# Moving 14 of 128 compares from ScalarE to VectorE in a graph-attention kernel on eight cores

## The chip, the cores and the metric

The kernel runs on one Trainium2 chip, on 8 cores, each of which works on one of the 8 graphs of the batch and shares nothing with the others. The metric is device time in microseconds of the slowest core.

## The reference

One layer of graph attention with a residual and layer norms. Per graph: 2048 nodes, 256 features, 4 heads of 64; the adjacency holds 0 or 1 here, so one of five edge types occurs. Cut to what is computed:

```python
h = einsum('bnd,hde->bhne', x, W)
e_src = einsum('bhne,he->bhn', h, a_src[:, 0])
e_dst = einsum('bhne,he->bhn', h, a_dst[:, 0])
weight = leaky_relu(e_src[..., :, None] + e_dst[..., None, :], 0.01)
weight = where(adj == 0, -1e9, weight)
dst = einsum('bhij,bhje->bhie', softmax(weight), h) + bias
out = layernorm_per_head(relu(dst) + h) * gamma + beta
x = layernorm(x + heads_side_by_side(out))
```

## The kernel before, in words

The exponential of a leaky ReLU of a sum falls apart into products of row and column factors, one pair for a positive sum and one for a negative sum. So the kernel never makes the 2048 x 2048 weights. It compares scores to find the sign of each sum, masks the edges with that sign, and lets TensorE sum the scaled features over the masked edges.

The work is cut into 8 units: `n = 4 * half + head`, so units 0 to 3 are the heads of the first 1024 rows and units 4 to 7 those of the second 1024. A unit has four groups (`q` = 0 to 3; "second group" is q = 1, "fourth group" is q = 3), and a group has four chunks (`c`) of 128 columns. That makes 8 x 4 x 4 = 128 compares.

A group passes through three engines. ScalarE compares (L405): one ACTIVATE per chunk, Relu of the row scores `sB` plus a column score times 2^100, written as one-byte values into `Us[q]`, 4 bytes apart, since the four chunks of a group are interleaved. VectorE makes the masks with bitwise operations on 32-bit words: `Gm` (L635), the edges with a positive sum, and `Lm` (L639), those without; heads named in `WHOLE_HEADS` (head 1, units 1 and 5) need `Gm` alone. TensorE then runs 128 matmuls per group (L555 to L559; L548 to L552 for a whole head), and 8 more (L562) in a unit's last group.

Semaphores hold this together. `u_done` tells VectorE that ScalarE has finished a group. `gl_done` tells TensorE that masks are ready, and ScalarE that a `Us` buffer is free again (ScalarE may be four groups ahead). `used` tells VectorE that TensorE has used up one of 4 mask slots, and that a unit's sums stand in PSUM. `acc_free` gives PSUM back. SP loads the row scores `sB` of units 4 to 7 when the compares that read the buffer are done.

The order on VectorE is written by hand: for units 1 to 7, `compare(n, q)` and `masks(n, q)` group by group, and between them the sums of the unit before (`unit`, L653 to L665, in units 1 to 5 behind the third group's masks, in units 6 and 7 behind the second's), the head statistics (L684 to L692), their factors (L698) and looks at the edges (L644). VectorE's `compare` returns at once where `DVE_SHARE[n][q]` is 0, as it is everywhere before the change. In unit 7 VectorE waits for GpSimd's `head_apply` (L343 to L346) ahead of its output statistics (L703), then come the masks of the second group. ScalarE's last four compares stand behind the square root (L412) of unit 7's third-group step, which waits for VectorE's last head statistics. Behind the last group come sums, norms and stores on VectorE and ScalarE.

Of the kernel before, what the change touches and what calls it, by code (L numbers as in the profile page):

```python
# [34 lines left out]
WARM_BEATS = 80  # L35


DVE_SHARE = [(0, 0, 0, 0)] * 8
WHOLE_HEADS = (1,)
FEATURE_ORDER = list(range(8, 16)) + list(range(8))  # L40
MASK_SLOTS = 4
# [23 lines left out]
def wait(eng, sem, value):  # L65

    if value > 0:
        eng.wait_ge(sem, value)
# [9 lines left out]
def fast_pass(nc, flag, y_out, x, x_cols, adj_cols, w_rows, w_cols, a_cols, bias, gamma, beta, out):  # L78
# [21 lines left out]
    with ctx:  # L100
# [143 lines left out]

        cmp_count = [sum(sum(c > 0 for c in DVE_SHARE[m]) for m in range(n)) for n in range(UNITS + 1)]
        ln_index = {(half, h0): half * 2 + i for half in range(HALVES) for i, (h0, _) in enumerate(LN_HEADS[half])}
# [134 lines left out]
        def _(act):  # L381
# [11 lines left out]
            def compare(n, q):  # L393
# [9 lines left out]
                wait(act, gl_done, k - 3)  # L403
                for c in range(4 - DVE_SHARE[n][q]):
                    last = nc.scalar.activation(Us[q][:, :, c], sB[:, h, :], ACT.Relu,  # L405
# [168 lines left out]
        def _(dve):  # L574
# [36 lines left out]
            def compare(n, q):  # L611

                h = n % H
                if DVE_SHARE[n][q] == 0:
                    return
                if n < 2:
                    dve.wait_ge(sB_set, 2 * n + 2)
                else:
                    dve.wait_ge(sB_in[n], 16)
                for c in range(4 - DVE_SHARE[n][q], 4):  # L620
                    last = V.tensor_scalar(Us[q][:, :, c], sB[:, h, :], dneg[:, h, 4 * q + c:4 * q + c + 1],
# [646 lines left out]
```

## Time and profile before

| what | value |
|---|---|
| median of 3 runs | 257.15 us (255.17 to 259.84) |
| span of the profiled execution, slowest core | 257.9 us (cores: 251.0 to 257.9) |
| busy on that core: PE, DVE, ACT, POOL | 207.5, 174.9, 188.8, 123.4 us |
| ScalarE's compares, L405 | 128, 172.5 us busy |
| VectorE's masks, L635 and L639 | 32 and 24, 44.3 and 39.6 us busy |
| chain that ended last | PE 63%, DVE 16%, POOL 8%, issue 7% |

The page gives no other time for the profiled execution than its span. Busy time of PE overlaps itself, since matmuls are pipelined. Idle time of an engine costs only where something that ends last waits for it. In the rows PE is TensorE, DVE is VectorE, ACT is ScalarE, POOL is GpSimd.

### The profile page before, as it was taken

The numbers are of one execution on the slowest core, as the hardware profiler recorded it, in microseconds if no ns is written. First come the engines' busy times: TensorE is split into PE (matmuls) and PEld (weight loads), VectorE is DVE, ScalarE is ACT, GpSimd is POOL, SyncE is SP. The second block draws the span as 40 slices with busy tenths as digits, with TensorE's granted clock in tenths as the row PEclk, the third lists the DMA queues.
The fourth block names the chain that finished last, engine by engine and source line by source line (L and its number), as shares of the span: only waits on it lengthen the run. The fifth ranks groups of instructions, "written<-read, shape, count | busy, mean of one in ns | idle before, by whom it ended". The sixth has DMA issues, their size and how long they took to land.

```text
span 257.9 us, 9562 instructions; the slowest of 8 cores (251.0 to 257.9 us)
## 1 busy us (share of the span) xinstructions
PE 207.5 (80%) x4370; PEld 197.4 (77%) x4370; DVE 174.9 (68%) x373; ACT 188.8 (73%) x171; POOL 123.4 (48%) x112
## 2 busy tenths in 40 slices
PE   8999899579585199999999999999996993768000
PEld 8698658568575199999999999999996993758000
DVE  1224876999121475589999899794389949857880
ACT  2499099999994576945999999999999910446400
POOL 1060026989999999998000980000006999370000
PEclk9957888866778668888888888889998897797855
DMA  6969999999999960000200000000000000002222
GB/s 129 267 55 75 73 87 81 116 106 113 111 72 150 260 183 10 3 3 3 86 3 5 4 5 3 3 5 3 3 3 3 3 5 1 3 3 81 84 81 94
DMA packets 7967, 15.30 MB, mean 59 GB/s; under 512 B 624, under 2 KB 5488, under 8 KB 7920
## 3 DMA queue, kind: packets, MB, share of 16 engines
q0 software_dynamic: 1152, 4.19, 20.7%
q1 hardware_dynamic: 6624, 10.16, 16.6%
q8 instruction: 36, 0.59, 1.0%
q10 hardware_dynamic: 144, 0.26, 0.4%
q14 instruction: 11, 0.09, 0.1%
HBM read 25.04 MB, written 2.16 MB: 105 GB/s over the span
## 4 chain that ended last, share of the span: by engine, by line
PE 63%; DVE 16%; POOL 8%; issue 7%; ACT 2%; DVEq 0%; POOLq 0%
PE acc L557 7%; PE acc L555 7%; PE acc L556 7%; PE acc L559 7%; PE acc L549 7%; PE acc L548 6%; PE acc L492 6%; PE acc L552 3%; PE acc L551 3%; PE acc L473 3%; PE acc L457 2%; DVE Lm L639 2%; ACT Us L405 2%; PE acc L481 2%; DVE st L703 2%
## 5 line engine op out<-in xcount | busy, mean ns | idle before, releaser
L405 ACT ACTIVATE Us<-sB,dpos 128x1024 fp8e4<-128x1024 f32 x128 | 172.5, 1589 | 17.2 <-DVE Lm L639 10.7
L555 PE MATMUL acc<-Xh,Gm 128*128 128x65 f16 x768 | 114.2, 205 | 13.0 <-DVE Lm L639 10.4
L557 PE MATMUL acc<-Xh,Lm 128*128 128x65 f16 x768 | 114.1, 205 | 3.7 <-issue 3.6
L556 PE MATMUL acc<-Xh,Gm 128*128 128x65 f16 x768 | 114.1, 206 | 2.9 <-issue 2.9
L559 PE MATMUL acc<-Xh,Lm 128*128 128x65 f16 x768 | 114.1, 206 | 0.0
L555 PEld LDWEIGHTS acc<-Xh,Gm 128*128 128x128 fp8e4 x768 | 81.2, 106 | 13.6 <-DVE Lm L639 10.9
L557 PEld LDWEIGHTS acc<-Xh,Lm 128*128 128x128 fp8e4 x768 | 81.1, 106 | 5.6 <-issue 5.6
L559 PEld LDWEIGHTS acc<-Xh,Lm 128*128 128x128 fp8e4 x768 | 81.0, 105 | 1.5 <-issue 1.5
L556 PEld LDWEIGHTS acc<-Xh,Gm 128*128 128x128 fp8e4 x768 | 80.7, 105 | 0.2 <-issue 0.2
L549 PE MATMUL acc<-Xh,Gm 128*128 128x130 f16 x256 | 51.3, 237 | 8.3 <-issue 8.3
L635 DVE TENSOR_TENSOR Gm<-Us,Mt 128x1024 uint32<-128x1024 uint32 x32 | 44.3, 1387 | 19.5 <-ACT Us L405 10.6
L548 PE MATMUL acc<-Xh,Gm 128*128 128x130 f16 x256 | 51.1, 231 | 0.0
L551 PE MATMUL acc<-Xw,Mt 128*128 128x65 f16 x256 | 50.3, 204 | 0.0
L552 PE MATMUL acc<-Xw,Mt 128*128 128x65 f16 x256 | 50.1, 202 | 0.0
L343 POOL TENSOR_TENSOR hx<-hx,lnM 128x512 f32<-128x512 f32 x7 | 10.0, 1423 | 65.5 <-DVE rs L698 65.2
L639 DVE SCALAR_TENSOR_TENSOR Lm<-Us,Mt 128x1024 uint32<-128x1024 uint32 x24 | 39.6, 1651 | 0.0
L322 POOL TENSOR_TENSOR Tt<-hx,Bx 128x520 f32<-128x520 f32 (+1 forms) x20 | 23.2, 1158 | 22.7 <-DVE Bx L812 19.1
L549 PEld LDWEIGHTS acc<-Xh,Gm 128*128 128x128 fp8e4 x256 | 26.0, 102 | 8.5 <-issue 8.5
L551 PEld LDWEIGHTS acc<-Xw,Mt 128*128 128x128 fp8e4 x256 | 27.3, 107 | 0.0
L552 PEld LDWEIGHTS acc<-Xw,Mt 128*128 128x128 fp8e4 x256 | 27.2, 106 | 0.0
L548 PEld LDWEIGHTS acc<-Xh,Gm 128*128 128x128 fp8e4 x256 | 26.4, 103 | 0.0
L324 POOL TENSOR_TENSOR Xh<-Tt,Xh 128x520 f16<-128x520 f32 (+1 forms) x18 | 21.1, 1170 | 1.5
(129 smaller groups left out, 282.0 us busy)
## 6 DMA issues: line engine op xcount, KB each, us to landing
Mt<-adj_cols POOLq DMA_DIRECT2D x8, 512.0 KB, 26.6
sB<-score_rows SPq DMA_DIRECT2D x6, 512.0 KB, 14.8
xT<-x_cols SPq DMA_DIRECT2D x4, 512.0 KB, 9.0
xT<-x SPq DMA_DIRECT2D x2, 1024.0 KB, 46.5
out<-xT SPq DMA_DIRECT2D x1, 1024.0 KB, 4.5
out<-xT SPq DMA_DIRECT2D x1, 512.0 KB, 2.9
out<-xT SPq DMA_DIRECT2D x2, 256.0 KB, 2.2
wc<-w_cols ACTq DMA_DIRECT2D x1, 256.0 KB, 3.3
```

The source lines that it names most:

```text
L322: chain(G.tensor_tensor(t, hx[:, ts, h, :], factors, ALU.mult))
L405: last = nc.scalar.activation(Us[q][:, :, c], sB[:, h, :], ACT.Relu, bias=dpos[:, h, 4 * q + c:4 * q + c + 1], scale=BIG, saturate=False)
L548: nc.tensor.matmul(to[:, 0:2 * E1], upper, v[:, 0:2 * E1], start=first, stop=False, skip_group_check=True)
L549: nc.tensor.matmul(to[:, 0:2 * E1], upper, v[:, 2 * E1:4 * E1], start=False, stop=False, skip_group_check=True)
L551: nc.tensor.matmul(to[:, E1:2 * E1], edges, w[:, 0:E1], start=False, stop=False, skip_group_check=True)
L552: last = nc.tensor.matmul(to[:, E1:2 * E1], edges, w[:, E1:2 * E1], start=False, stop=(q == Q - 1 and c == 3), skip_group_check=True)
L555: nc.tensor.matmul(to[:, 0:E1], upper, v[:, 0:E1], start=first, stop=False, skip_group_check=True)
L556: nc.tensor.matmul(to[:, 0:E1], upper, v[:, E1:2 * E1], start=False, stop=False, skip_group_check=True)
L557: nc.tensor.matmul(to[:, E1:2 * E1], lower, v[:, 2 * E1:3 * E1], start=False, stop=False, skip_group_check=True)
L559: last = nc.tensor.matmul(to[:, E1:2 * E1], lower, v[:, 3 * E1:4 * E1], start=False, stop=(q == Q - 1 and c == 3), skip_group_check=True)
L635: last = V.tensor_tensor(mask_words(Gm, k), u, edge_words(m), ALU.bitwise_and)
L639: V.scalar_tensor_tensor(mask_words(Lm, k), u, 0xFFFFFFFF, edge_words(m), ALU.bitwise_xor, ALU.bitwise_and).then_inc(gl_done, 1)
```

## The change

In units 1 to 7, the second and fourth groups give their last chunk (`c` = 3) to VectorE: ScalarE makes three compares there instead of four, and VectorE makes one, a tensor-scalar is-greater-than of `sB` with the negated column score as a scalar per partition, ahead of the masks of the same group in its own order. Units 0 and the first and third groups stay as they are. VectorE's compare adds a wait on `sB_in` (units 2 to 7) or `sB_set` (unit 1), and `masks` and SP's loads then wait for the compare count `v_cmp` too.

```diff
-DVE_SHARE = [(0, 0, 0, 0)] * 8
+DVE_SHARE = [(0, 0, 0, 0)] + [(0, 1, 0, 1)] * 7
```

The lines that this switches on, unchanged themselves:

```python
for c in range(4 - DVE_SHARE[n][q], 4):
    last = V.tensor_scalar(Us[q][:, :, c], sB[:, h, :], dneg[:, h, 4 * q + c:4 * q + c + 1],
                           None, ALU.is_gt, saturate=False)
last.then_inc(v_cmp, 1)
```

## Rows read from the trace of the kernel before

**Rows 1.** Spans and mean granted TensorE clock of the cores.
```profile
core 0: 255.3 us, clock 0.817
...
core 2: 252.2 us, clock 0.896
...
core 6: 257.9 us, clock 0.800
core 7: 254.2 us, clock 0.796
```

**Rows 2.** Busy tenths in 40 slices of the span (6.4 us each), core 6.
```profile
PE   8999899579585199999999999999996993768000
...
DVE  1224876999121475589999899794389949857880
```

**Rows 3.** Windows, core 6: PE, PEld, DVE, ACT, POOL busy, PE clock, DMA.
```profile
120.00:162.00 42.00, 42.00 (x1236) 42.00 (x1233) 39.70 (x73) 41.74 (x33) 13.27 (x10) 0.81 0.05 16
...
168.00:187.00 19.00, 19.00 (x424) 19.00 (x421) 10.89 (x14) 19.00 (x17) 0.00 (x0) 0.96 0.01 3
```

**Rows 4.** Timeline, core 6, TensorE: the last matmul of unit 4 (start, duration).
```profile
163.66 0.20 PE L562 MATMUL acc<-hs,ones 128*128 128x65 bf16 x1
```

**Rows 5.** Timeline, core 6, VectorE: masks of unit 4's third and fourth groups.
```profile
142.97 1.91 DVE L635 TENSOR_TENSOR Gm<-Us,Mt 128x1024 uint32<-128x1024 uint32 x1 [1.51 <-ACT Us L405]
...
156.20 1.22 DVE L639 SCALAR_TENSOR_TENSOR Lm<-Us,Mt 128x1024 uint32<-128x1024 uint32 x1
```

**Rows 6.** Timeline, core 7, VectorE: masks of units 2 to 4.
```profile
109.61 1.65 DVE L639 SCALAR_TENSOR_TENSOR Lm<-Us,Mt 128x1024 uint32<-128x1024 uint32 x1
...
121.00 2.30 DVE L635 TENSOR_TENSOR Gm<-Us,Mt 128x1024 uint32<-128x1024 uint32 x1
...
132.72 1.22 DVE L635 TENSOR_TENSOR Gm<-Us,Mt 128x1024 uint32<-128x1024 uint32 x1
...
140.96 1.17 DVE L635 TENSOR_TENSOR Gm<-Us,Mt 128x1024 uint32<-128x1024 uint32 x1
...
154.14 2.11 DVE L639 SCALAR_TENSOR_TENSOR Lm<-Us,Mt 128x1024 uint32<-128x1024 uint32 x1
```

**Rows 7.** Timeline, core 7, TensorE: start of unit 4's fourth group.
```profile
156.31 0.21 PE L555 MATMUL acc<-Xh,Gm 128*128 128x65 f16 x1 [3.14 <-DVE Lm L639]
```

**Rows 8.** Windows, core 0, TensorE: busy, clock, DMA share, GB/s.
```profile
150.00:156.00 6.00, 2.77 (x71) 0.70 0.01 3
156.00:162.00 6.00, 6.00 (x126) 0.57 0.01 3
```

**Rows 9.** Timeline, core 6, ScalarE: compares from unit 4's second group on.
```profile
131.95 43.15 ACT L405 ACTIVATE Us<-sB,dpos 128x1024 fp8e4<-128x1024 f32 x32
```

**Rows 10.** Timeline, core 6, past unit 5: VectorE, then ScalarE.
```profile
187.87 0.70 DVE L653 TENSOR_TENSOR low<-acc,rowf 128x520 f32<-128x520 f32 x1 [4.74 <-PE acc L562]
...
209.82 2.71 DVE L703 BATCH_NORM_STATS2 st<-xT 128x6 f32<-128x256 f32 x8 [3.33 <-POOL xT L346]
...
228.46 1.23 DVE L635 TENSOR_TENSOR Gm<-Us,Mt 128x1024 uint32<-128x1024 uint32 x1 [3.43 <-ACT Us L405]
...
222.89 5.46 ACT L405 ACTIVATE Us<-sB,dpos 128x1024 fp8e4<-128x1024 f32 x4
```

**Rows 11.** Groups by form, core 6 (busy us, mean ns, idle); last, one mask's timeline row.
```profile
L754 DVE TENSOR_SCALAR seen<-seen 128x1024 uint32<-128x1024 uint32 x1 | 0.7, 693 | 0.0
...
L389 ACT ACTIVATE Gm<-xT 128x512 f32<-128x512 f32 x8 | 4.9, 619 | 7.6 <-DMA xT<-x_cols 7.6
...
114.53 2.30 DVE L635 TENSOR_TENSOR Gm<-Us,Mt 128x1024 uint32<-128x1024 uint32 x1
```

**Rows 12.** Timeline: a small tensor-scalar on cores 6 and 7; then GpSimd, core 7.
```profile
121.84 0.17 DVE L689 TENSOR_SCALAR lnM<-lnT 128x16 f32<-128x16 f32 x1
...
113.91 1.16 DVE L689 TENSOR_SCALAR lnM<-lnT 128x16 f32<-128x16 f32 x1
...
112.34 14.35 POOL L331 TENSOR_TENSOR xT<-xT,betaB 128x512 f32<-128x512 f32 x8
```

## The prediction

> **What bounds the kernel now.** I read the spans of all cores first [rows 1]. The time is that of the slowest core, and here that is core 6 with 257.9 us; cores 0 and 7 follow with 255.3 and 254.2 us, and all three show a mean granted TensorE clock of about 0.8, while core 2, for one, shows 0.9. So no account of one core alone will do: a change that costs the others more than core 6 hands them the end.
>
> Next the busy slices of core 6 [rows 2]. From about 90 us to about 192 us TensorE is full, and the windows from 120 to 162 and from 168 to 187 us say the same: 42.00 of 42 us and 19.00 of 19 us busy, at a granted clock of 0.81 (a mean between the two levels, 1.2 and 2.4 GHz) and then 0.96 [rows 3]. What decides is who waits for whom. The last matmul of unit 4 runs at 163.66 us [rows 4]. Matmuls pass at 1236 in 42 us [rows 3], 29.4 per us, so the 136 matmuls of the fourth group of unit 4 began about 4.6 us earlier, at 159.1 us. Its masks were ready at 156.20 + 1.22 = 157.4 us [rows 5]. That lead of 1.7 us is the smallest that VectorE has over TensorE on core 6 in the steady stretch. On core 7 there is no lead: the masks end at 154.14 + 2.11 = 156.25 us [rows 6] and TensorE, idle for 3.14 us, starts at 156.31 us [rows 7]. On core 0 TensorE is idle for 6.00 - 2.77 = 3.23 us from 150 to 156 us, and the clock of the window behind is 0.57 of full speed, near the lower level [rows 8].
>
> So VectorE's queue up to that one group is what matters. VectorE was not waiting for much there: on core 6 it waited 1.51 us for ScalarE ahead of the third group of unit 4 [rows 5]; on core 7 the row of that mask, at 140.96 us, names no idle time, so nothing was waited for [rows 6]. ScalarE runs 32 compares in 43.15 us without a gap, 1.35 us each [rows 9], but almost all of its lateness lands where TensorE has work queued.
>
> After unit 5 the chain of waits changes. TensorE hands unit 5 over at 187.87 us; then VectorE's sums feed GpSimd, which VectorE waits for until 209.82 us; the masks of unit 7's second group and the statistics of head 2 in the second half follow; they let ScalarE make the last four compares from 222.89 us on, in 5.46 us; VectorE masks at 228.46 us, and TensorE and the tail follow [rows 10].
>
> **The change, part by part.** ScalarE loses 14 compares. Thirteen of them, 13 x 1.35 = 17.5 us of ScalarE, lie beside TensorE work and are worth nothing to the end, except for the 1.51 us for which core 6 waits. The cover is TensorE's queue of finished masks; were it gone, each would be worth at most its 1.35 us. The fourteenth, in the fourth group of unit 7, lies in the chain: the four compares at 222.89 us become three, a gain of 1.36 us (5.46 / 4) [rows 10]. VectorE makes its part in the 3.43 us in which it now idles ahead of 228.46 us, so that is free.
>
> VectorE gains 14 compares, and the trace has no such instruction: 1024 fp32 in, one-byte values out, 4 bytes apart, and a scalar per partition. From below, the tensor-scalar of 1024 words took 0.69 us [rows 11]; from above, the two-input masks of 1024 words took 1.22 us [rows 6] and 2.30 us [rows 11]. A price below nothing is excluded, since the queue is in order. Which is nearest? A one-input tensor-scalar of 16 elements took 0.17 us on core 6, and 1.16 us on core 7 at 113.91 us, amid a run of GpSimd from 112.34 to 126.69 us [rows 12]. So this kind of instruction does wait for GpSimd, about 1.0 us. I take 0.69 us alone and 1.7 us beside GpSimd. What is left open is the one-byte write with gaps: ScalarE, which writes it now, took 1.35 us for 1024 elements against 0.62 us for 512 dense ones [rows 9, 11], 0.1 us more than twice, so I leave it out of the sum and in the range, whose end is the 2.30 us.
>
> By the Trainium skill's page VectorE: DVE Perf Modes, section on the perf-mode tier table, an fp32 tensor-scalar in SBUF takes 1227 ns for 2048 elements, about 0.7 us for 1024 as an estimate; the 0.69 us row agrees. By that alone the five compares ahead of the critical group would cost 3.5 us instead of the 6.0 us below.
>
> Five compares stand ahead of that group: those of unit 2's fourth group, of unit 3's second and fourth, and of unit 4's second and fourth. Masks, head statistics and the next compares queue behind each on VectorE; TensorE waits for the masks, ScalarE for the buffer that the masks free. The two of unit 1 and the first of unit 2 fall between 62 and 98 us, where VectorE's slices stand at 1 to 7 tenths [rows 2], so there is room ahead of the masks.
>
> - Core 7: the masks at 121.00 and 154.14 us took 2.30 and 2.11 us, so GpSimd was busy, the one at 132.72 us took 1.22 us, and the one at 109.61 us 1.65 us, in between [rows 6]; the fifth place, 137 us, I put with 132 us. Sum 1.2 + 1.7 + 0.69 + 0.69 + 1.7 = 6.0 us, nothing absorbed. TensorE's idle of 3.14 us becomes 9.1 us. On core 0 the idle of 3.23 us was followed by a window of 126 matmuls, where the pace of 29.4 per us makes 176: 50 / 29.4 = 1.7 us lost [rows 3, 8]. For core 7, which has yet to pay this, I take 1.5 us of 0 to 1.7. Work pushed later may meet the higher clock: 6.0 x (0.96 - 0.81) = 0.9 us at most [rows 3], half of it taken, minus 0.4 us. Shift 7.1 us.
> - Core 0: core 7's 6.0 us carried over, its clock loss already paid, minus 0.4 us. Shift 5.6 us.
> - Core 6: GpSimd is busy only for the first (the mask of 2.30 us at 114.53 us [rows 11]); 1.7 + 4 x 0.69 = 4.5 us, less the 1.51 us wait, 3.0 us, less the lead of 1.7 us: 1.3 us.
>
> In the tail two VectorE compares come in ahead of the end. That of unit 6's fourth group is covered by the wait for GpSimd up to 209.82 us, but GpSimd gives way to it: 0 to 0.6 us. That of unit 7's second group lies on the chain, ahead of that group's masks: 0.69 to 1.7 us, with GpSimd busy; I take 1.7. With 0.3 us for the first and the 1.36 us gained: plus 0.6 us, between minus 0.7 and plus 0.9 us.
>
> One more queue is touched. SP's loads of score rows now wait for VectorE's compare count as well, so that of unit 7 goes out some 6 us later, behind unit 3's last compare. ScalarE has not begun unit 7 by 131.95 + 43.15 = 175.1 us [rows 9]: nothing, with some 40 us of cover; were that gone, the load's lateness would be ScalarE's.
>
> Sums against the profiled execution: core 7 254.2 + 7.1 + 0.6 = 261.9 us, core 0 255.3 + 5.6 + 0.6 = 261.5 us, core 6 257.9 + 1.3 + 0.6 = 259.8 us. The slowest goes from 257.9 to 261.9 us, plus 4.0 us. The page gives the span alone for that execution; it lies 0.3% above the median 257.15 us of the three runs (255.17 to 259.84). On the median: 257.15 + 4.0 = **261.2 us**. About 2% is what a measurement of this kernel tells from no change, here 252.0 and 262.3 us.
>
> **The rivals.** *The compare costs more than 2%.* If each of the five meets GpSimd, or the gapped one-byte write adds half a microsecond, core 7 is late by 5 x 1.7 = 8.5 to 5 x 2.3 = 11.5 us, plus 1.1 us of clock and 0.6 to 1.2 us of tail: 264.4 to 268 us on core 7, 263.6 to 267 us on the median. It decides from a mean price of 1.4 us per compare on core 7. For it: masks of 2.30 us; against it: the mask of 1.22 us at one of the five places and the neighbour that I put with it [rows 6]. The Trainium skill's page SBUF — State Buffer, section Who interferes with whom, has VectorE's two-port modes and GpSimd share one lock that is held for a whole instruction. By that rule the loser pays up to a GpSimd instruction each time, this rival's lower end. Chance 0.33.
>
> *The compare is cheap and hidden.* At 0.69 us everywhere core 7 is late by 3.5 + 1.1 us and the tail gains 0.7 us: 258.1 us; core 6 is not late at all, 257.2 us. On the median 257.4 us. For it: VectorE has idle time; against it: the row of 1.16 us [rows 12]. Chance 0.2.
>
> *ScalarE was the pace.* If TensorE's stretch shortened because ScalarE runs ahead, the gain would be the 1.51 us and the 1.36 us on core 6, 257.15 - 2.87 = 254.3 us on the median; against it stands TensorE full at 42.00 of 42 us [rows 3]. Chance 0.04, and 0.02 for more than 2%.
>
> **How the numbers follow.** Forecast 0.43, rivals 0.33, 0.2 and 0.04. Of the forecast, nothing beyond 2% either way is counted; of the first rival all is. So faster 0.02, same 0.65, slower 0.33. The range, from the cheap case's 257.0 to 265.5 us inside the dear one, leaves out about 2 in 10.
>
> **What would show it.** VectorE's new line at about 0.7 us with GpSimd idle and 1.7 us beside it; ScalarE's compares at 114; on core 7 TensorE waiting some 9 us for the masks of unit 4's fourth group, with a clock drop behind it; on core 6 a first wait there; three compares, about 4.1 us, behind the last square root. The prediction is wrong if the new line takes over 2 us alone, or if TensorE's wait at that group doesn't grow.

## The result, and the profile after

The changed kernel took 264.55 us (median of 6 runs, 263.54 to 265.47), the kernel before 256.95 us in the same comparison (6 runs, 253.62 to 259.84). The ratio is 1.0321, 95% interval 1.024 to 1.0403: slower. The forecast time, 261.2 us, was 3.35 us short; its range, up to 265.5 us, holds the result; its likeliest class, within 2%, does not. A second comparison on another chip gave 1.0211 (1.0156 to 1.0265). The intervals overlap from 1.024 to 1.0265. In every run of the changed kernel in the first comparison two or four cores showed a mean granted clock near 0.80, in the second comparison none did: the cores above 0.87 have a mean span of 256.9 us in the first and 256.6 us in the second, the others 261.4 us, so the larger ratio goes with the lower clock and not with a dearer change.

I read the cores of the changed kernel first (span, mean granted clock), against [rows 1]:

```profile
core 0: 258.5 us, clock 0.882
...
core 4: 261.0 us, clock 0.807
...
core 6: 259.9 us, clock 0.792
core 7: 261.7 us, clock 0.813
```

Core 7 is the slowest, as forecast, and 261.7 us is within 0.2 us of the forecast span. Yet the time of this very run is 263.54 us, 1.84 us above its slowest span; in every run with both numbers the difference is 1.74 to 1.92 us. So, by this difference, the 257.9 us of [rows 1] belong to a run of about 259.7 us, which is the slowest of the three runs before (259.84 us) and not one 0.3% above the median. In that execution cores 0, 1, 6 and 7 ran at a lower mean clock, 0.80 to 0.82, than in most runs of the kernel before, and the forecast took its step from there.

The profile page of the changed kernel, slowest core, two groups (busy, mean ns, idle before and its releaser):

```profile
L405 ACT ACTIVATE Us<-sB,dpos 128x1024 fp8e4<-128x1024 f32 x114 | 153.7, 1502 | 26.7 <-DVE Lm L639 13.7
L555 PE MATMUL acc<-Xh,Gm 128*128 128x65 f16 x768 | 109.8, 201 | 21.4 <-DVE Lm L639 18.5
```

ScalarE makes 114 compares, and idles for VectorE's masks; as forecast, none of this idle time is put down to SP's loads. TensorE's idle time that VectorE's second mask ends is 18.5 us on this core, 12.4 us on core 7 before. The new line, by form, core 7:

```profile
L621 DVE TENSOR_SCALAR Us<-sB,dneg 128x1024 fp8e4<-128x1024 f32 x14 | 15.3, 1091 | 0.3
```

One by one, VectorE's timeline on core 7 (start, duration), against [rows 6]:

```profile
109.60 1.01 DVE L621 TENSOR_SCALAR Us<-sB,dneg 128x1024 fp8e4<-128x1024 f32 x1
...
120.48 2.28 DVE L635 TENSOR_TENSOR Gm<-Us,Mt 128x1024 uint32<-128x1024 uint32 x1
...
123.82 0.81 DVE L621 TENSOR_SCALAR Us<-sB,dneg 128x1024 fp8e4<-128x1024 f32 x1
124.67 1.23 DVE L635 TENSOR_TENSOR Gm<-Us,Mt 128x1024 uint32<-128x1024 uint32 x1
...
133.12 0.85 DVE L621 TENSOR_SCALAR Us<-sB,dneg 128x1024 fp8e4<-128x1024 f32 x1
...
138.55 0.83 DVE L621 TENSOR_SCALAR Us<-sB,dneg 128x1024 fp8e4<-128x1024 f32 x1
...
154.29 1.71 DVE L621 TENSOR_SCALAR Us<-sB,dneg 128x1024 fp8e4<-128x1024 f32 x1
156.10 1.92 DVE L635 TENSOR_TENSOR Gm<-Us,Mt 128x1024 uint32<-128x1024 uint32 x1
157.94 1.21 DVE L639 SCALAR_TENSOR_TENSOR Lm<-Us,Mt 128x1024 uint32<-128x1024 uint32 x1
```

The compare takes 0.81 to 0.85 us alone and 1.71 us beside GpSimd here (up to 1.87 us on other cores). The five ahead of unit 4's fourth group sum to 5.21 us, but that group's masks are ready at 159.15 us, only 2.9 us later than the 156.25 us of [rows 6]. TensorE's timeline there, the answer to [rows 7], and its windows, the answers to [rows 8] and [rows 3] (PE, PEld, DVE, ACT, POOL busy, clock, DMA):

```profile
159.21 0.23 PE L555 MATMUL acc<-Xh,Gm 128*128 128x65 f16 x1 [4.20 <-DVE Lm L639]
```

```profile
168.00:187.00 19.00, 19.00 (x383) 19.00 (x381) 13.31 (x17) 19.00 (x16) 0.00 (x0) 0.82 0.01 3
...
159.20:165.50 6.30, 6.29 (x136) 6.30 (x137) 6.13 (x27) 6.08 (x6) 0.00 (x0) 0.59 0.01 3
```

TensorE idles 4.20 us, starts 2.9 us later than before, and then runs the group's 136 matmuls in 6.3 us at a granted clock of 0.59, where the pace of [rows 3] makes it 4.6 us and core 7 before passed 139 in 4.80 us from 156.30 us on. From 168 to 187 us it does 383 matmuls at 0.82, which was 438 at 0.96 on core 7 before. On core 6 the forecast had a first wait of TensorE at this group; it is 3.57 us, but e1 below has 3.21 us there without the change.

Past unit 5, on core 7, VectorE's timeline and then ScalarE's, against [rows 10]:

```profile
191.19 0.70 DVE L653 TENSOR_TENSOR low<-acc,rowf 128x520 f32<-128x520 f32 x1 [9.50 <-PE acc L562]
...
213.50 2.71 DVE L703 BATCH_NORM_STATS2 st<-xT 128x6 f32<-128x256 f32 x8 [2.19 <-POOL xT L346]
...
216.93 0.80 DVE L621 TENSOR_SCALAR Us<-sB,dneg 128x1024 fp8e4<-128x1024 f32 x1
217.76 2.13 DVE L635 TENSOR_TENSOR Gm<-Us,Mt 128x1024 uint32<-128x1024 uint32 x1
...
232.37 1.70 DVE L635 TENSOR_TENSOR Gm<-Us,Mt 128x1024 uint32<-128x1024 uint32 x1 [1.38 <-ACT Us L405]
...
236.25 0.83 DVE L718 SCALAR_TENSOR_TENSOR nmr<-mv,rs 128x8 f32<-128x8 f32 x1
```

```profile
228.11 4.12 ACT L405 ACTIVATE Us<-sB,dpos 128x1024 fp8e4<-128x1024 f32 x3
```

From unit 5's sums to the end it is 261.7 - 191.19 = 70.5 us. ScalarE's last compares are three, in 4.12 us; the mask behind them took 1.70 us, where [rows 10] has 1.23.

### The profile page after: what moved, and what is told of

It is laid out like the page before. It is cut to its first block and busy times, and to the rows that moved or that the text cites. A ratio compares the mean times of both kernels' runs of the same rounds, so it can differ in the third digit from the quotient of the medians.

```text
span 261.7 us, 9576 instructions; the slowest of 8 cores (255.8 to 261.7 us)
## 1 busy us (share of the span) xinstructions
PE 204.5 (78%) x4370; PEld 194.4 (74%) x4370; DVE 195.2 (75%) x387; ACT 170.3 (65%) x157; POOL 127.9 (49%) x112
## 5 line engine op out<-in xcount | busy, mean ns | idle before, releaser
L405 ACT ACTIVATE Us<-sB,dpos 128x1024 fp8e4<-128x1024 f32 x114 | 153.7, 1502 | 26.7 <-DVE Lm L639 13.7
L555 PE MATMUL acc<-Xh,Gm 128*128 128x65 f16 x768 | 109.8, 201 | 21.4 <-DVE Lm L639 18.5
L557 PE MATMUL acc<-Xh,Lm 128*128 128x65 f16 x768 | 109.6, 202 | 6.6 <-issue 6.6
L556 PE MATMUL acc<-Xh,Gm 128*128 128x65 f16 x768 | 109.8, 203 | 2.4 <-issue 2.4
L559 PE MATMUL acc<-Xh,Lm 128*128 128x65 f16 x768 | 109.5, 202 | 0.0
L555 PEld LDWEIGHTS acc<-Xh,Gm 128*128 128x128 fp8e4 x768 | 79.4, 103 | 22.6 <-DVE Lm L639 19.4
L557 PEld LDWEIGHTS acc<-Xh,Lm 128*128 128x128 fp8e4 x768 | 79.3, 103 | 6.1 <-issue 6.1
L559 PEld LDWEIGHTS acc<-Xh,Lm 128*128 128x128 fp8e4 x768 | 79.2, 103 | 3.3 <-issue 3.1
L556 PEld LDWEIGHTS acc<-Xh,Gm 128*128 128x128 fp8e4 x768 | 78.9, 103 | 0.2 <-issue 0.2
L549 PE MATMUL acc<-Xh,Gm 128*128 128x130 f16 x256 | 53.9, 244 | 3.1 <-issue 3.1
L548 PE MATMUL acc<-Xh,Gm 128*128 128x130 f16 x256 | 53.6, 238 | 0.0
L551 PE MATMUL acc<-Xw,Mt 128*128 128x65 f16 x256 | 52.4, 210 | 0.0
L552 PE MATMUL acc<-Xw,Mt 128*128 128x65 f16 x256 | 52.0, 206 | 0.0
L635 DVE TENSOR_TENSOR Gm<-Us,Mt 128x1024 uint32<-128x1024 uint32 x32 | 48.3, 1516 | 4.4 <-issue 2.4
L343 POOL TENSOR_TENSOR hx<-hx,lnM 128x512 f32<-128x512 f32 x7 | 11.3, 1608 | 68.6 <-DVE rs L698 68.4
L639 DVE SCALAR_TENSOR_TENSOR Lm<-Us,Mt 128x1024 uint32<-128x1024 uint32 x24 | 38.6, 1610 | 0.0
L549 PEld LDWEIGHTS acc<-Xh,Gm 128*128 128x128 fp8e4 x256 | 26.7, 104 | 3.3 <-issue 3.3
L552 PEld LDWEIGHTS acc<-Xw,Mt 128*128 128x128 fp8e4 x256 | 28.3, 111 | 0.0
L551 PEld LDWEIGHTS acc<-Xw,Mt 128*128 128x128 fp8e4 x256 | 28.3, 110 | 0.0
L548 PEld LDWEIGHTS acc<-Xh,Gm 128*128 128x128 fp8e4 x256 | 27.1, 106 | 0.0
```

The costliest lines, as they stand in the source:

```text
L548: nc.tensor.matmul(to[:, 0:2 * E1], upper, v[:, 0:2 * E1], start=first, stop=False, skip_group_check=True)
L549: nc.tensor.matmul(to[:, 0:2 * E1], upper, v[:, 2 * E1:4 * E1], start=False, stop=False, skip_group_check=True)
L551: nc.tensor.matmul(to[:, E1:2 * E1], edges, w[:, 0:E1], start=False, stop=False, skip_group_check=True)
L552: last = nc.tensor.matmul(to[:, E1:2 * E1], edges, w[:, E1:2 * E1], start=False, stop=(q == Q - 1 and c == 3), skip_group_check=True)
L555: nc.tensor.matmul(to[:, 0:E1], upper, v[:, 0:E1], start=first, stop=False, skip_group_check=True)
L556: nc.tensor.matmul(to[:, 0:E1], upper, v[:, E1:2 * E1], start=False, stop=False, skip_group_check=True)
```

## The experiments

The theory under test, A where the expectations give it a letter: VectorE's queue sets the end at two places, ahead of unit 4's fourth group and in the tail; the loss goes with the number of compares put there; and the profiled execution of before was no typical one. The main rivals: the loss lies in the other units' compares or in ScalarE's order, and the waits found are only where it shows. Figures in us were expected at the level of the first comparison. The kernel before had medians of 255.55 us (e1 to e4), 254.31 us (e5 to e8) and 257.37 us (e9, e10), so ratios decide.

**e1, the kernel before once more.** No edit.

> The kernel before once more, for a second profile of it. Theory A (the profiled execution that the prediction started from was a slow one among those of before; its span lay some 2 us under its time): the slowest core here has a span of about 255 us, some 2 us under the run's time of about 257 us, and TensorE begins unit 4's fourth group at 155 to 157 us on the cores where it has to wait. Theory B (the profiled execution was typical and the gap between span and time is small): a slowest span near 257 us.

Measured 256.9 us, slowest span 255.1 us. Four of its cores:

```profile
core 0: 251.4 us, clock 0.901
...
core 3: 255.1 us, clock 0.809
...
core 6: 252.3 us, clock 0.900
core 7: 251.3 us, clock 0.892
```

Core 6, the slowest before with 257.9 us at 0.800, ends at 252.3 us at 0.900; cores 2 and 3 have the lower clock now. So [rows 1] showed which cores had the lower clock in that execution, and nothing that belongs to core 6. That is theory A's third part. TensorE began unit 4's fourth group at 150.9 to 155.3 us, earlier than expected on seven of eight cores.

**e2 and e3, the change cut in two.** Units 2 to 4 in e2, units 1, 5, 6 and 7 in e3 (Z is a row of zeros, O is (0, 1, 0, 1)).

```diff
-DVE_SHARE = [Z] + [O] * 7
+DVE_SHARE = [Z] * 2 + [O] * 3 + [Z] * 3        # e2
+DVE_SHARE = [Z] + [O] + [Z] * 3 + [O] * 3      # e3
```

> VectorE makes one chunk in the second and fourth groups of units 2, 3 and 4 alone, 6 compares. Theory A (what costs is VectorE's queue ahead of unit 4's fourth group, and the clock that TensorE loses in that wait): nearly the whole slowdown, 263.5 us, between 262 and 265 us; TensorE starts that group at 158 to 160 us as with the whole change. Theory B (the tail past unit 5, or the compares everywhere, cost): no more than 6 of 14 parts, about 260 us or less; if the tail alone, 257 us.

> The other 8 compares alone, those of units 1, 5, 6 and 7. Theory A: 257.5 us, between 256.5 and 258.5 us: unit 1 and units 5 and 6 fall where VectorE's masks are ahead, unit 7's second group adds 0.8 us or more to the chain and GpSimd's delay some 0.3 us, unit 7's fourth group takes 1.36 us off. Theory B: 8 of 14 parts of the slowdown, about 261 us; if the tail alone costs, 264 us.

Measured: e2 258.53 us, ratio 1.0128 (0.9989 to 1.0268), unclear by itself; e3 256.5 us, ratio 1.0084 (1.003 to 1.0138), a small loss. By VectorE's timeline of all cores, the masks of unit 4's fourth group are ready at 153.3 us in e1 (median of 8 cores), at 156.3 us in e2 and at 153.5 us in e3. So only e2 moves that group, and e3's loss lies elsewhere. In time both miss theory A: with 256.95 us as before it had 1.020 to 1.031 for e2 and 0.998 to 1.006 for e3. Nor do the times tell it from the rival, since a loss of 2.1% shared out by compares would be 0.9% and 1.2%, which both intervals hold; the traces do.

**e5, the whole change again,** on another chip, beside e6 to e8.

> The whole change once more, beside its parts on one chip. Theory A (the cost is VectorE's queue ahead of unit 4's fourth group, some 3 to 4 us with TensorE's clock loss behind it, and about 1 us in the tail): about 1.02 times the kernel before, the sum of the two parts measured, 1.0128 and 1.0084, between 1.015 and 1.032. Theory B (the parts hinder each other): 1.03 or more.

Measured 260.06 us, ratio 1.0211 (1.0156 to 1.0265), which is the sum of the halves, 1.28% + 0.84%, though e2's interval is wide. Over the 12 and 4 runs that the ratio is taken from, the mean core went from 250.99 to 256.63 us and the slowest from 252.58 to 258.18 us: 5.6 us each. Here VectorE's timeline on core 0, e1 (clock 0.901) and then e5 (0.886):

```profile
125.22 0.69 DVE L653 TENSOR_TENSOR low<-acc,rowf 128x520 f32<-128x520 f32 x1
...
139.00 1.86 DVE L635 TENSOR_TENSOR Gm<-Us,Mt 128x1024 uint32<-128x1024 uint32 x1 [1.56 <-ACT Us L405]
...
152.20 1.22 DVE L639 SCALAR_TENSOR_TENSOR Lm<-Us,Mt 128x1024 uint32<-128x1024 uint32 x1
...
182.52 0.70 DVE L653 TENSOR_TENSOR low<-acc,rowf 128x520 f32<-128x520 f32 x1 [3.61 <-PE acc L562]
...
204.50 2.71 DVE L703 BATCH_NORM_STATS2 st<-xT 128x6 f32<-128x256 f32 x8 [3.35 <-POOL xT L346]
...
211.28 0.69 DVE L653 TENSOR_TENSOR low<-acc,rowf 128x520 f32<-128x520 f32 x1
...
224.29 2.12 DVE L639 SCALAR_TENSOR_TENSOR Lm<-Us,Mt 128x1024 uint32<-128x1024 uint32 x1
...
226.64 2.17 DVE L703 BATCH_NORM_STATS2 st<-xT 128x6 f32<-128x192 f32 x8
```

```profile
128.11 0.69 DVE L653 TENSOR_TENSOR low<-acc,rowf 128x520 f32<-128x520 f32 x1
...
156.81 1.21 DVE L639 SCALAR_TENSOR_TENSOR Lm<-Us,Mt 128x1024 uint32<-128x1024 uint32 x1
...
187.31 0.70 DVE L653 TENSOR_TENSOR low<-acc,rowf 128x520 f32<-128x520 f32 x1 [6.80 <-PE acc L562]
...
209.63 2.71 DVE L703 BATCH_NORM_STATS2 st<-xT 128x6 f32<-128x256 f32 x8 [2.19 <-POOL xT L346]
...
217.94 0.69 DVE L653 TENSOR_TENSOR low<-acc,rowf 128x520 f32<-128x520 f32 x1
...
230.13 2.12 DVE L639 SCALAR_TENSOR_TENSOR Lm<-Us,Mt 128x1024 uint32<-128x1024 uint32 x1
...
233.23 2.18 DVE L703 BATCH_NORM_STATS2 st<-xT 128x6 f32<-128x192 f32 x8
```

The L653 rows are the sums of units 2, 5 and 6; the L639 rows are the last masks of unit 4 and, behind unit 6's sums, of unit 7. From unit 2's sums to the masks of unit 4's fourth group: 153.42 - 125.22 = 28.2 us before, 158.02 - 128.11 = 29.9 us now; the three compares in between cost 3.35 us (0.82, 0.83, 1.70), and the wait of 1.56 us for ScalarE is gone. Over all cores the stretch is 27.4 to 28.2 us before and 29.9 us on every core after. In the tail, from unit 5's sums: 21.98 became 22.32 us to the first L703, 6.78 became 8.31 us to unit 6's sums, 15.36 became 15.29 us to the second L703. With the rest to the ends of 251.4 and 258.2 us, the tail is 68.9 and 70.9 us on core 0, 2.0 us more; the mean over eight cores is 69.1 and 70.6 us, and 70.6 us in e3 as well, whose 0.84% of 255.55 us is 2.1 us.

**e9 and e10, the dose.** Two compares in each of e2's six groups (e9), and one compare alone, in unit 4's fourth group (e10).

```diff
+DVE_SHARE = [Z] * 2 + [(0, 2, 0, 2)] * 3 + [Z] * 3    # e9
+DVE_SHARE = [Z] * 4 + [(0, 0, 0, 1)] + [Z] * 3        # e10
```

> In the second and fourth groups of units 2 to 4 VectorE makes two chunks each, 12 compares instead of 6. Theory A (each compare ahead of unit 4's fourth group delays that group by its own 0.8 us, and TensorE's wait there is paid in full): the masks of that group come some 3 to 4 us later than with one chunk each, so about 1.028 of before, between 1.022 and 1.035, against 1.0128 for one each. Theory B (what costs is that TensorE falls into a wait at all, with its clock drop, and not how long the wait is): about 1.015, hardly more than with one chunk each.

> One compare alone, that of unit 4's fourth group, the last ahead of the critical masks. Theory A (queue time): it meets GpSimd and takes 1.6 to 1.7 us, and these masks come about 0.8 to 1.6 us later: 1.003 to 1.007 of before. Theory B (the lateness is made earlier, at units 2 and 3, where GpSimd's additions run): no difference, 1.000.

Measured: e9 265.37 us, ratio 1.04 (1.0241 to 1.0559); e10 258.92 us, ratio 1.0115 (0.9963 to 1.0267). On core 5 of e9, VectorE's timeline and TensorE's:

```profile
155.23 3.23 DVE L621 TENSOR_SCALAR Us<-sB,dneg 128x1024 fp8e4<-128x1024 f32 x2
```

```profile
160.97 0.24 PE L555 MATMUL acc<-Xh,Gm 128*128 128x65 f16 x1 [7.30 <-DVE Lm L639]
```

The stretch from unit 2's sums to these masks, by the same rows as above, is 32.2 us in e9, 29.9 us in e2 and 28.6 to 29.2 us in e10: each further step of compares adds to it, 2.3 us from e2 to e9 for some 3.3 us of compares, and e9 gains nothing in time from a ScalarE that has 12 compares fewer. In e10 the compare met GpSimd on three cores only (1.51 to 1.55 us); on the others it took 0.80 to 0.87 us, not the expected 1.6 to 1.7 us. In times, e9 is clear, at 1.04 above the 1.035 that theory A allowed, and e10 is inconclusive: its interval holds no change as well as the 1.0 us that its stretch grew by.

**e4, e6, e7 and e8, work taken out of the queue.** The two edge looks (L644) that stand on VectorE between the sums of unit 3 and the masks of unit 4's fourth group feed nothing before the guard in unit 5. e4 is the whole change with both moved there; e6 moves them in the kernel before; e7 keeps one compare of the change, that of unit 7's fourth group; e8 is e6 and e7 together.

```diff
                 if n < 6:
                     unit(n - 1)
-                if n == 4:
-                    look(5)
-                    look(6)
...
                 if n == 5:
+                    look(5)
+                    look(6)
                     look(7)
...
+DVE_SHARE = [Z] * 7 + [(0, 0, 0, 1)]    # e7, e8
```

> The whole change, and the two looks at the edges that stand ahead of unit 4's fourth group in VectorE's order (two instructions, 4.1 us there) moved behind unit 5's fourth group. Theory A: TensorE starts unit 4's fourth group about 4 us earlier than with the change, at 154 to 156 us, most of its wait and its clock drop go: 258.5 us, between 257 and 260 us, although all 14 compares are still made. Theory B (the compares cost for another reason, as their number, ScalarE's buffers or the loads of scores): 264.5 us stays.

> The kernel before, with no compare on VectorE, and the two looks ahead of unit 4's fourth group moved behind unit 5's fourth group. Theory A (VectorE's queue ahead of that group already bounded the kernel before): masks ready at about 149 us on the cores that waited, TensorE starts that group some 3 to 4 us earlier, at 150 to 151 us, with no clock drop behind it, and the time is 251 to 253 us, 0.98 to 0.99 of before. Theory B (ScalarE's pace of 5.4 us a group takes over as the bound): the masks wait for ScalarE at that group or the next, and the gain is under 1 us.

> One compare alone goes to VectorE, that of unit 7's fourth group. Theory A (that one lies on the chain of the tail and VectorE is idle there): minus 1.36 us, 0.995 of before, from the start of ScalarE's last compares to the end. Theory B (VectorE's compare, beside GpSimd there, ends no sooner than ScalarE's fourth chunk would): no difference.

> The two together: looks moved and unit 7's last chunk on VectorE. Theory A: the gains add, 250 to 251.5 us, about 0.98 of before. Theory B: as for the two, no gain from one of them.

Measured: e4 257.59 us, ratio 1.0102 (0.9955 to 1.0249), unclear; e6 251.37 us, 0.9885 (0.9836 to 0.9934); e7 253.5 us, 0.9965 (0.9939 to 0.999); e8 249.95 us, 0.9827 (0.9777 to 0.9877). TensorE on core 0 of e4 at unit 4's fourth group, and on core 5 of e6, its slowest, the window around that group:

```profile
153.34 0.21 PE L555 MATMUL acc<-Xh,Gm 128*128 128x65 f16 x1 [1.23 <-DVE Lm L639]
```

```profile
147.00:162.00 15.00, 15.00 (x421) 15.00 (x418) 10.72 (x29) 15.00 (x13) 2.87 (x2) 1.00 0.01 3
```

In e4 the group starts with 1.23 us of idle time on core 0 and 2.0 to 2.6 us on the others, where e5 has 5.76 us on core 0 and 3.35 to 5.76 us on the others; the stretch from unit 2's sums is 26.8 us on 7 of 8 cores. The clock drop goes only in part: this group's matmuls take 5.9 to 6.0 us on five cores of e4 and 4.6 us on three. In e6 TensorE has no gap there on core 5: 15.00 of 15 us busy, 421 matmuls, granted clock 1.00. Nor has it on cores 0 and 4; the other five wait 0.7 to 0.8 us, and the clock in this window is 1.00 on all eight. So the kernel before already paid for VectorE's queue at this group, and taking 4 us of looks out of it gives 1.15%. e8 beats both kernels, by 1.7% and, over its own comparison's e5, 3.9% (249.95 against 260.06 us).

## Why the prediction was right and wrong

The forecast found the place and the price; what it made of them missed in three terms and in the step from a core's span to the time.

- **The place was right.** VectorE's queue at unit 4's fourth group sets TensorE's start there: e2 moves it, e3 does not, e4 and e6 move it back. ScalarE as the pace, the last rival, is out: 12 compares fewer in e9 bought nothing.
- **The price of the compare was nearly right.** 0.69 and 1.7 us were taken; 0.81 to 0.85 and 1.71 us were measured, and 5.21 us for the five on core 7, against 6.0 us. On core 6, put at 4.5 us, two of them met GpSimd in full and not one, and the five took 6.4 us. The dear rival's mean price of 1.4 us was not reached on core 7 (5.21 / 5 = 1.04 us), nor did each of the five meet GpSimd: three did not. The time fell where that rival put it, 263.6 to 267 us, but not by its mechanism. The Trainium skill's page SBUF — State Buffer, section Who interferes with whom, says that in VectorE's two-port modes whichever engine issues first holds the shared ports for a whole instruction, and the other blocks fully. The 0.9 us between 0.83 and 1.71 us agree, but only where an instruction of GpSimd was already in flight.
- **"Nothing absorbed" on core 7 was wrong.** The five took 5.21 us, but the masks are ready 2.9 us later, and 1.1 us of that were there at unit 1's sums, ahead of all five (105.68 against 104.56 us). From there on the stretch grew by 1.8 us: its masks sum to 26.6 us, where the trace before has 30.5 us, as GpSimd's residual additions (L331) ended at 121.68 instead of 126.69 us and fewer masks met them. That saving is not shown to come from the change: L331 began at 108.70 us, ahead of the first of the five compares, and over eight cores these masks sum to 28.2 us (first profile) and 28.3 us (e1) before, 27.8 and 28.2 us (e5) after. Over eight cores of e1 and e5, 5.9 us of compares lengthened the stretch by 4.7 us; waits such as the 1.56 us for ScalarE on core 0 took up most of the rest. The masks came 3.4 us late, as unit 1's sums began 1.4 us earlier in e5; where they begin differs by 12 us between cores of the kernel before (98.3 to 110.6 us). TensorE's wait was 4.20 us and not 9.1: 3.14 + 2.9 - 1.8, as TensorE itself ran out of work 1.8 us later (155.01 instead of 153.17 us).
- **The clock.** The loss in the group behind the wait was sized rightly: 6.3 - 4.6 = 1.7 us, against 1.5. The 0.4 us given back by a higher clock later did not come: on core 7 unit 5's sums are 191.19 - 185.46 = 5.7 us later than before, 2.9 of queue, 1.7 of this group and 1.1 more, in unit 5 at the lower clock. Elsewhere the loss had mostly been paid before: seven of e1's eight cores took 5.7 to 6.8 us for this group.
- **The tail was mis-sized: 1.0 to 2.0 us, not 0.6.** It grew by 1.8 us on core 7 and by 2.0 us on core 0 (e1 to e5), as the mean of eight cores by 1.0 and 1.5 us. Unit 6's compare cost 0.34 us (0.3 taken), unit 7's second group 1.53 us (1.7 taken). The term that missed is the 1.36 us gained by three compares instead of four. It is in the rows, but the compare put into VectorE's idle time stretched GpSimd's work there (L343 took 1.50 instead of 1.06 us), and the next mask took 1.70 instead of 1.23 us. So unit 7's last masks are ready 14.31 instead of 15.13 us behind unit 6's sums (230.13 + 2.12 - 217.94 and 224.29 + 2.12 - 211.28): 0.8 us are left for TensorE. On VectorE the small L718 then took 0.83 instead of 0.17 us, so that 15.36 us became 15.29: 0.1 us is left there. Calling that compare free was the error, since the idle time was VectorE's and not GpSimd's.
- **Still, that compare alone gains.** In its time e7 is 0.35% (0.9 us) faster. The traces show where it can come from: in the six with this compare moved (the first profile after, e3, e4, e5, e7, e8) TensorE's last group takes 4.6 us on all 48 cores; in the six without it, 11 of 48 cores take 5.7 to 6.0 us (on core 2 before, at a granted clock of 0.71) and end about 1 us later. That the earlier start keeps the clock up is argued from this, not tested.
- **The step that failed** is the last of the sum: "The slowest goes from 257.9 to 261.9 us, plus 4.0 us", put on the median. The forecast for core 7's span, 261.9 us, met 261.7 us by luck, out of terms that missed in both directions (6.0 + 1.5 - 0.4 + 0.6 against 2.9 + 1.7 + 1.1 + 1.8). Core 0, forecast to move by 6.2 us, moved by 3.2 us, and core 4 by 10.0 us, its clock falling from 0.906 to 0.807. But the 4.0 us were the distance from core 7 after to a core 6 that stood at a granted clock of 0.800 in that one execution, 5.6 us above its span in e1. The shift at one and the same core, 6.2 us on core 0 in the forecast and 5.6 us as the mean of all in e5's comparison, is what the median gets. With it the forecast would have been 263.4 us, beyond the 2% bound; the same follows from 261.9 us plus the 1.8 us between span and time, 263.7 us.

## What to carry to other kernels

Before work goes to an engine that looks idle on average, find the consumer that waits latest in its queue, on every core, and count the moved instructions ahead of it; the relieved engine pays back only waits that someone saw. If that queue holds work that nobody needs yet, moving that work out is worth more than balancing: 1.15% here for two moved lines. Take the change of each core against itself, at the same clock, before taking the slowest core; check that the profiled execution is one of the median before adding a difference to the median.

## What the runs showed of the hardware

- A tensor-scalar compare of 1024 fp32 into one-byte values 4 bytes apart took 0.79 to 0.85 us on core 7 where GpSimd did not hold it up, some 0.1 us over the dense 0.69 us of [rows 11]; ScalarE took 1.37 us (4.12 / 3) for the same chunk. The Trainium skill's page VectorE: DVE Perf Modes, section on the perf-mode tier table, has 1227 ns for 2048 fp32 elements of a tensor-scalar in SBUF, about 0.7 us for 1024 as an estimate. The 0.69 us agree; what the gaps, the type and the per-partition scalar each add to it was not told apart.
- Of a mask and a GpSimd addition that overlapped, the one that began first was the short one. On core 7 before, unit 7's second-group mask began at 210.84 us, ahead of L346 at 210.94 us, and they took 1.22 and 2.23 us. With the compare of 0.80 us inserted, L346 began first, at 217.03 us, and took 1.78 us, and the mask at 217.76 us took 2.13 us.
- A wait of 4.20 us of TensorE was followed by 136 matmuls at a granted clock of 0.59, between the levels of 1.2 and 2.4 GHz; where the wait was gone or under 1 us (e6) the clock stood at 1.00. A wait alone does not tell: in e4 TensorE waited 2.61 us on core 1 and on core 6, and the group behind took 5.9 us on the one and 4.6 us on the other.
